# The final part of a two-layer kernel: sums in PSUM on TensorE, weighting and normalising on ScalarE, statistics and gate on VectorE

## The chip, the cores and the metric

The kernel runs on one core of one Trainium2 chip. The metric is the time on the device in microseconds (us) of one execution; it is taken several times, and the median counts. Everything is f32 unless a row says otherwise.

## What is computed

Two layers over x of 4 x 1024 x 128 (batch, time, channels), each `x + s * silu(ffn)`, where `s` is an attention of the normalised x. The change touches only the end of the second layer: the mixture of experts, its layer norm and the gate.

```python
x = x + s * g                        # first layer
xn = _layernorm(x, axis=-1)
s = _L1_attn_ref(xn, W_in, W_out)    # a linear attention by prefix sums
# _L1_ffn_ref: flat = xn as 4096 rows of 128, 8 experts, the best 2 of each row
logits = flat @ router_w.T + router_b
topk_vals, topk_idx = top_k(logits, 2)
topk_w = softmax(topk_vals)
for e in range(8):
    cw = sum(where(topk_idx == e, topk_w, 0), -1)
    y = gelu(flat @ w1[e].T + b1[e]) @ w2[e].T + b2[e]
    out = out + y * cw[:, None]
out = _layernorm(out + flat, ln_w, ln_b)
x = x + s * silu(out)
```

## The kernel before

The 4096 rows are 32 tiles of 128 rows, one row to a partition. In program order the kernel has three parts. The first (to about 450 us) is the first layer and the routing. In the second TensorE, VectorE and ScalarE work through the 32 chunks of the second attention (the recurrence), and between them through 23 passes of the experts: each pass takes 512 gathered rows through one expert and stores the result, without bias and unweighted, to the DRAM buffer `ybuf`. The third, the final part, is what the change rewrites. Each engine runs its own instruction list in order; semaphores that the code waits on by hand are the only order between engines.

The final part has eight rounds (`TAUS`), one for every 128 time steps, and a round has the four tiles of the four batches (`B`), so its tiles are 128x512.

- POOL's `gather(n)` issues eight indirect DMAs, one for each tile and each of its two experts, which fetch 128 rows of `ybuf` into `yg`. Rounds 0 to 4 are issued as soon as the last pass is stored, while the recurrence still runs; those of rounds 5 to 7 stand behind `deviation(0)` to `deviation(2)`.
- TensorE's `bias_terms(n)` turns the weights of the eight experts (`cw`) round with four transposes into `m_ps`; ScalarE's `cw_copy(n)` copies them out (`cwt`); four products with the second bias of the experts go to `d_ps[n % 2]` (which the profile calls `e_ps`).
- VectorE's `combine(n)` adds the residual `xn1_all` and that bias product into `acc`, adds the eight fetched tiles weighted by `rs`, and takes mean and variance of each row (`bn_stats`, `bn_aggr`).
- POOL's `deviation(n)` makes the inverse root of the variance: an add (`L567`) and a power (`L569`).
- VectorE's `gate(n)` normalises (`L1443`), applies `ln_w` and `ln_b`, multiplies by `s1` (half of the attention's result), waits for ScalarE's tanh, completes the SiLU and adds x; the store follows on SP's queue.

VectorE's loop calls `combine(n)` and then `gate(n - 1)`, so the root of round n is taken while the gate of round n - 1 is computed. ScalarE's loop has the tanh of round n and then `cw_copy(n + 2)`.

## Time and profile before

| | us |
|---|---|
| median of 3 runs | 889.66 (888.42 to 891.03) |
| profiled execution, its own time | 887.27 |
| its span in the profile | 885.4 |
| busy in the span: TensorE, VectorE, ScalarE, POOL | 586.2, 660.9, 445.3, 434.3 |

The span runs from the first to the last instruction of the profiled execution; 1.87 us of its own time lie outside. Times below are counted from the span's start. PE is TensorE, PEld its weight loads, DVE VectorE, ACT ScalarE, POOL GpSimd, SPq the queue of SyncE. A row's bracket gives how long the engine sat idle before it and what ended that. "remote" is a releaser that the profile can't name. An f32 product shows as two matmul rows (a count of 2 for one call). The granted clock is a share of 2.4 GHz; 0.50 is 1.2 GHz.

### The profile page before, as it was taken

To read this page: it belongs to the slowest core of one execution; us is meant where nothing else is said; L and a number is where in the kernel's file an instruction comes from. 1 tells how busy PE (TensorE), PEld (TensorE's weight loads), DVE (VectorE), ACT (ScalarE), POOL (GpSimd) and SP (SyncE) were. 2 spreads that over 40 slices of the span, in tenths; PEclk is the share of its full clock that TensorE was granted. 3 is DMA by queue.
4 is the path that set the end of the run, shared out by engine and by line. 5 is a ranking of instruction groups with operands and counts; after the bars stand their busy time and mean duration, and the time that the engine had idled before them with its cause. 6 is when DMAs were issued, how large, how long until landed. Compare 5 with 4: busy or idle time off the path is not lost.

```text
span 885.4 us, 22247 instructions
## 1 busy us (share of the span) xinstructions
PE 586.2 (66%) x7049; PEld 396.1 (45%) x7049; DVE 660.9 (75%) x1711; ACT 445.3 (50%) x1075; POOL 434.3 (49%) x697
## 2 busy tenths in 40 slices
PE   1888887877888888863426777777777776324220
PEld 0455555555555555641113555555555553112110
DVE  4688777777777777755844798989898898616778
ACT  1465555554454555520416787878787783201001
POOL 3144455544445777736752344444444443764721
PEclk9999999999899999985556999999999997655555
DMA  9999999100000000000122133333323311211211
GB/s 244 341 282 286 289 288 287 39 0 0 0 0 11 20 19 18 20 5 27 44 72 65 57 97 97 96 97 97 97 96 97 97 61 42 51 50 33 68 31 36
DMA packets 127372, 80.93 MB, mean 91 GB/s; under 512 B 11832, under 2 KB 118208, under 8 KB 127296
## 3 DMA queue, kind: packets, MB, share of 16 engines
q1 hardware_dynamic: 122160, 70.97, 26.8%
q0 software_dynamic: 5136, 9.02, 3.9%
q8 instruction: 38, 0.62, 0.3%
q14 instruction: 38, 0.31, 0.1%
HBM read 18.85 MB, written 49.55 MB: 77 GB/s over the span
## 4 chain that ended last, share of the span: by engine, by line
PE 33%; DVE 29%; issue 18%; POOL 8%; ACT 5%; another core or an unknown queue 2%; SPq 2%; DVEq 1%; DMA 1%; POOLq 0%; ACTq 0%
PE m_ps L1044 4%; PE e_ps L1056 4%; PE p_ps L921 3%; DVE yts L1389 3%; POOL experts_sb L561 3%; PE y_ps L1007 3%; PE p_ps L1000 2%; PE q_ps L951 2%; DVE pr L1386 2%; POOL xbuf L492 2%; PE q_ps L1008 2%; DVE x_all L1203 2%; DVE pr L1388 1%; ACT vd L635 1%
## 5 line engine op out<-in xcount | busy, mean ns | idle before, releaser
L608 ACT ACTIVATE pexp<-e_ps 128x512 f32<-128x512 f32 x128 | 76.4, 597 | 78.9 <-PE e_ps L867 72.9
L1044 PE MATMUL m_ps<-xs,wb 128*128 128x512 f16 x276 | 80.4, 403 | 19.8 <-issue 18.6
L1139 DVE TENSOR_REDUCE mneg<-m_ps 128x4 bf16<-128x512 f32 x128 | 84.6, 682 | 3.9 <-PE m_ps L834 3.7
L561 POOL DMA_INDIRECT experts_sb<-ybuf,slots x64 | 64.2, 1003 | 32.3 <-issue 18.9
L492 POOL DMA_INDIRECT xbuf<-x,slots x64 | 65.9, 1029 | 16.5 <-issue 16.2
L1016 PE MATMUL p_ps<-eye_sb,yn 128*128 128x128 f32 x32 | 11.6, 363 | 79.0 <-DVE yn L1394 58.2
L635 ACT COPY vd<-p_ps 64x64 f32<-64x64 f32 x128 | 27.0, 211 | 73.1 <-DVE early L1174 70.8
L884 PE MATMUL y_ps<-pexp,vd 128*32 128x128 f32 x512 | 55.6, 287 | 2.9 <-ACT pexp L608 0.8
L519 POOL COPY xs<-xs 128x128 f16<-128x128 f16 x32 | 11.6, 364 | 83.6 <-ACT xs L640 82.4
L1345 DVE TENSOR_SCALAR early<-p_ps 128x256 f32<-128x256 f32 x32 | 13.6, 423 | 51.6 <-ACT vs L682 48.2
L555 POOL TENSOR_TENSOR pexp<-qt,pexp 128x512 f16<-128x512 f32 x24 | 30.4, 1265 | 43.4 <-ACT pexp L728 43.4
L848 PE MATMUL e_ps<-early 128*128 128x256 bf16 x256 | 51.0, 280 | 0.2
L555 POOL TENSOR_TENSOR pexp<-rot,pexp 128x512 f16<-128x512 f32 x24 | 27.8, 1157 | 46.3 <-ACT pexp L728 46.3
L1098 PE MATMUL e_ps<-b_sb,cwt 8*128 8x128 f32 x64 | 16.6, 436 | 49.9 <-ACT cwt L777 49.9
L555 POOL TENSOR_TENSOR vd<-qt,vd 128x512 f16<-128x512 f32 x22 | 27.6, 1255 | 40.1 <-ACT vd L728 40.1
L1369 DVE TENSOR_TENSOR kv<-kv,early 1x720 f32<-1x720 f32 x28 | 44.7, 1595 | 2.7 <-DVE kv L1366 1.2
L1044 PEld LDWEIGHTS m_ps<-xs,wb 128*128 128x128 f16 x276 | 25.8, 102 | 45.1 <-ACT vd L728 11.1
L864 PE MATMUL e_ps<-qt,early 32*64 32x128 f16 x512 | 45.1, 224 | 0.0
L1016 PEld LDWEIGHTS p_ps<-eye_sb,yn 128*128 128x128 f32 x32 | 4.8, 151 | 89.9 <-DVE yn L1394 65.0
L1056 PE MATMUL e_ps<-wb,pexp 128*128 128x128 f16 x576 | 43.5, 230 | 1.3 <-POOL pexp L555 1.3
L1056 PEld LDWEIGHTS e_ps<-wb,pexp 128*128 128x128 f16 x576 | 38.9, 104 | 11.0 <-POOL pexp L555 3.4
L951 PE MATMUL q_ps<-eye_sb,xs 128*128 128x128 f16 x256 | 20.0, 222 | 34.0 <-POOL xs L521 33.7
(223 smaller groups left out, 2112.4 us busy)
## 6 DMA issues: line engine op xcount, KB each, us to landing
xbuf<-zero_sb SPq DMA_DIRECT2D x71, 256.0 KB, 4.0
ybuf<-zero_sb SPq DMA_DIRECT2D x71, 256.0 KB, 3.7
wb<-experts_sb SPq DMA_DIRECT2D x46, 256.0 KB, 2.3
xs<-xbuf SPq DMA_DIRECT2D x23, 256.0 KB, 2.7
ybuf<-vd SPq DMA_DIRECT2D x23, 256.0 KB, 2.2
experts_sb<-in_experts_w SPq DMA_DIRECT2D x8, 512.0 KB, 7.0
x_all<-in_x SPq DMA_DIRECT2D x8, 256.0 KB, 5.5
xbuf<-x,slots POOLq DMA_INDIRECT x64
```

The lines of the kernel that those rows point to most:

```text
L492: nc.gpsimd.indirect_dma_start(xbuf, bass.IndirectOffsetOnAxis(ap=slots[:, k, n:n + 1], axis=0), x16[:, n, :], None).then_inc(s_scattered, 16)
L555: nc.gpsimd.tensor_tensor(hid[i % 2][:, 1, f, :], gel[f], hid[i % 2][:, 0, f, :], ALU.subtract).then_inc(s_low, 1)
L561: nc.gpsimd.indirect_dma_start(yg[:, 2 * (B * n + b) + k, :], None, ybuf, bass.IndirectOffsetOnAxis(ap=slots[:, k, B * n + b:B * n + b + 1 ...
L608: nc.scalar.activation(pexp[:, j, :, :], e_ps[j % 2][:, :, :], ACT.Exp, scale=float(D) ** -0.5).then_inc(exp_ready.sem, 1)
L848: nc.tensor.matmul(ps[:, i, :], pair_sb[:, jp * NG + 2 * gg + i, :], mm_sb[:, n.batch, :], start=i == 0, stop=True, skip_group_check=True)
L864: nc.tensor.matmul(o[:, 0:P], k[:, W:2 * W], q[:, 0:P], start=False, stop=True, skip_group_check=True)
L884: nc.tensor.matmul(o, v[:, 1, :], w[:, 0:P], start=True, stop=True, skip_group_check=True)
L951: last = nc.tensor.transpose(q_ps[:, i, :], xs[:, n.batch, 4 * i:4 * i + 4, :, :].rearrange("p h s d -> p (h s d)"), eye16_sb[:, :])
L1044: last = nc.tensor.matmul(u_ps[f % 2], wb1[:, i % 2, f, a, :], xg16[:, i % 2, b, :], start=k == 0, stop=k == len(PARTS) - 1)
L1056: last = nc.tensor.matmul(d_ps[i % 2][:, b, :], hid[i % 2][:, x, f, b * P:b * P + P], wb2[:, i % 2, f, w, :], start=f == 0 and k == 0, sto ...
L1139: nc.vector.tensor_reduce(mneg[:, n.batch, j // 2, (j % 2) * NG:(j % 2) * NG + NG], m_ps[j % 2][:, :, :], AX.X, ALU.max, negate=True).then ...
L1369: done(nc.vector.tensor_tensor(kv[0:1, c % 2, :], kv[0:1, c % 2, :], carry[0:1, c % B, :], ALU.add), False)
```

## The change

The residual, the bias and the two fetched halves are now summed in PSUM: after the bias products TensorE multiplies the identity by `xn1_all` (128x512) into the same bank, and `mix(n)` adds two more identity products, one for each expert of the rows. ScalarE weights the fetched rows in place before (`weigh_rows`), eight ACTIVATEs, and normalises out of PSUM (`normalise`), four ACTIVATEs with the inverse root as scale and an offset as bias. VectorE's `spread(n)` takes the statistics from PSUM and adds the epsilon, `offset(n)` makes minus the mean times the inverse root. POOL keeps the power (`inverse_root`), and its gathers are issued two rounds ahead instead of five. `GATE` falls from 5 to 4, `y2` becomes double-buffered, `acc` and the epsilon tile go.

```diff
             def gather(n):
-                for b in range(B):
-                    for k in range(2):
-                        nc.gpsimd.indirect_dma_start(yg[:, 2 * (B * n + b) + k, :], None, ybuf,
+                for k in range(2):
+                    for b in range(B):
+                        nc.gpsimd.indirect_dma_start(yg[:, (2 * n + k) * B + b, :], None, ybuf,
                                                      bass.IndirectOffsetOnAxis(ap=slots[:, k, B * n + b:B * n + b + 1], axis=0)).then_inc(s_gathered[n], 16)
-            def deviation(n):
-
-                pool.wait_ge(s_spread, B * (n + 1))
-                nc.gpsimd.tensor_tensor(rstd2[:, n % 2, 0, :], mv2[:, n % 2, :, 1], eps2_sb[:, :], ALU.add).then_inc(s_rstd2, 1)
-                pool.wait_ge(s_rstd2, 2 * n + 1)
-                nc.gpsimd.tensor_tensor(rstd2[:, n % 2, 1, :], rstd2[:, n % 2, 0, :], half_sb[:, 0:1].to_broadcast([P, B]), ALU.pow).then_inc(s_rstd2, 1)
+            def inverse_root(n):
+
+                pool.wait_ge(s_rstd2, 3 * n + 1)
+                nc.gpsimd.tensor_tensor(rstd2[:, n % 2, 0, :], rstd2[:, n % 2, 0, :], half_sb[:, 0:1].to_broadcast([P, B]), ALU.pow).then_inc(s_rstd2, 1)
...
-            for n in range(5):
-                gather(n)
+            gather(0)
+            gather(1)
             for n in range(TAUS):
-                deviation(n)
-                if n + 5 < TAUS:
-                    gather(n + 5)
+                if n + 2 < TAUS:
+                    gather(n + 2)
+                inverse_root(n)
...
             def cw_copy(n):
                 act.wait_ge(s_cw_transposed, n + 1)
-                after(act, s_bias_summed, n - 1)
+                after(act, s_mixed, n - 1)
                 nc.scalar.copy(cwt[:, n % 2, :, :], m_ps[n % 2][0:E, :, :]).then_inc(s_cw_copied, 1)
+
+            def weigh_rows(n):
+
+                act.wait_ge(s_gathered[n], 16 * 2 * B)
+                for k in range(2):
+                    for b in range(B):
+                        t = B * n + b
+                        last = nc.scalar.mul(yg[:, (2 * n + k) * B + b, :], yg[:, (2 * n + k) * B + b, :], rs[:, 7 - k, t:t + 1])
+                    last.then_inc(s_weighed, 1)
+
+            def normalise(n):
+
+                act.wait_ge(s_rstd2, 3 * n + 3)
+                after(act, s_result, n - 1)
+                for b in range(B):
+                    last = nc.scalar.activation(y2[n % 2][:, b, :], d_ps[n % 2][:, b, :], ACT.Identity,
+                                                scale=rstd2[:, n % 2, 0, b:b + 1], bias=rstd2[:, n % 2, 1, b:b + 1])
+                last.then_inc(s_normed2, 1)
+
+            def tangent(n):
+
+                act.wait_ge(s_gate, GATE * n + 2)
+                nc.scalar.activation(e2, y2[n % 2], ACT.Tanh, scale=0.5).then_inc(s_tanh, 1)
             cw_copy(0)
             cw_copy(1)
+            weigh_rows(0)
             for n in range(TAUS):
-                act.wait_ge(s_gate, GATE * n + 3)
-                nc.scalar.activation(e2, y2, ACT.Tanh, scale=0.5).then_inc(s_tanh, 1)
+                if n:
+                    tangent(n - 1)
+                normalise(n)
                 if n + 2 < TAUS:
                     cw_copy(n + 2)
+                if n + 1 < TAUS:
+                    weigh_rows(n + 1)
+            tangent(TAUS - 1)
...
                 pe.wait_ge(s_cw_copied, n + 1)
-                after(pe, s_biased, n - 1)
+                after(pe, s_normed2, n - 1)
                 for b in range(B):
-                    last = nc.tensor.matmul(d_ps[n % 2][:, b, :], cwt[:, n % 2, b, :], b2_sb[:, :], start=True, stop=True)
-                last.then_inc(s_bias_summed, 1)
+                    nc.tensor.matmul(d_ps[n % 2][:, b, :], cwt[:, n % 2, b, :], b2_sb[:, :], start=b == 0, stop=False, skip_group_check=True)
+                nc.tensor.matmul(d_ps[n % 2], eye_sb[:, :], xn1_all[:, B * n:B * n + B, :], start=False, stop=False, skip_group_check=True)
+
+            def mix(n):
+
+                for k in range(2):
+                    pe.wait_ge(s_weighed, 2 * n + k + 1)
+                    last = nc.tensor.matmul(d_ps[n % 2], eye_sb[:, :], yg[:, (2 * n + k) * B:(2 * n + k) * B + B, :], start=False, stop=k == 1,
+                                            skip_group_check=True)
+                last.then_inc(s_mixed, 1)
             pe.wait_ge(s_gelu, 2 * FB * PASSES)
             pe.wait_ge(s_y_copied, PASSES)
+            bias_terms(0)
             for n in range(TAUS):
-                bias_terms(n)
+                if n + 1 < TAUS:
+                    bias_terms(n + 1)
+                mix(n)
...
-            def combine(n):
-
-                a, m = acc[n % 2], mv2[:, n % 2, :, :]
-                dve.wait_ge(s_bias_summed, n + 1)
-                nc.vector.tensor_tensor(a, xn1_all[:, B * n:B * n + B, :], d_ps[n % 2], ALU.add).then_inc(s_biased, 1)
-                dve.wait_ge(s_biased, n + 1)
-                dve.wait_ge(s_gathered[n], 16 * 2 * B)
-                for k in range(2):
-                    for b in range(B):
-                        t = B * n + b
-                        if k:
-                            dve.wait_ge(s_mixed, 2 * B * n + b + 1)
-                        nc.vector.scalar_tensor_tensor(a[:, b, :], yg[:, 2 * t + k, :], rs[:, 7 - k, t:t + 1], a[:, b, :],
-                                                       ALU.mult, ALU.add).then_inc(s_mixed, 1)
+            def spread(n):
+
+                m = mv2[:, n % 2, :, :]
+                dve.wait_ge(s_mixed, n + 1)
                 for b in range(B):
-                    dve.wait_ge(s_mixed, 2 * B * n + B + b + 1)
-                    nc.vector.bn_stats(stats2[:, b, :], a[:, b, :]).then_inc(s_stats2, 1)
+                    nc.vector.bn_stats(stats2[:, b, :], d_ps[n % 2][:, b, :]).then_inc(s_stats2, 1)
                 for b in range(B):
                     dve.wait_ge(s_stats2, B * n + b + 1)
                     nc.vector.bn_aggr(m[:, b, :], stats2[:, b, :]).then_inc(s_spread, 1)
+                dve.wait_ge(s_spread, B * (n + 1))
+                after(dve, s_normed2, n - 1)
+                nc.vector.tensor_scalar(rstd2[:, n % 2, 0, :], m[:, :, 1], 1e-12, None, ALU.add).then_inc(s_rstd2, 1)
+
+            def offset(n):
+
+                dve.wait_ge(s_rstd2, 3 * n + 2)
+                nc.vector.scalar_tensor_tensor(rstd2[:, n % 2, 1, :], mv2[:, n % 2, :, 0], -1.0, rstd2[:, n % 2, 0, :],
+                                               ALU.mult, ALU.mult).then_inc(s_rstd2, 1)
             def gate(n):
                     ins.then_inc(s_gate, 1)
                     dve.wait_ge(s_gate, at[0])
-                a, m, r = acc[n % 2], mv2[:, n % 2, :, :], res[n % 2]
-                dve.wait_ge(s_rstd2, 2 * n + 2)
-                for b in range(B):
-                    last = nc.vector.tensor_scalar(y2[:, b, :], a[:, b, :], m[:, b, 0:1], rstd2[:, n % 2, 1, b:b + 1], ALU.subtract, ALU.mult)
-                done(last)
-                done(nc.vector.tensor_tensor(y2[:, :, :], y2[:, :, :], lnw_sb[:, :].unsqueeze(1).to_broadcast([P, B, C]), ALU.mult))
-                done(nc.vector.tensor_tensor(y2[:, :, :], y2[:, :, :], lnb_sb[:, :].unsqueeze(1).to_broadcast([P, B, C]), ALU.add))
+                y, r = y2[n % 2], res[n % 2]
+                dve.wait_ge(s_normed2, n + 1)
+                done(nc.vector.tensor_tensor(y, y, lnw_sb[:, :].unsqueeze(1).to_broadcast([P, B, C]), ALU.mult))
+                done(nc.vector.tensor_tensor(y, y, lnb_sb[:, :].unsqueeze(1).to_broadcast([P, B, C]), ALU.add))
                 after(dve, s_out[n % 2], 16 * (n // 2))
-                done(nc.vector.tensor_tensor(r, y2[:, :, :], s1_all[:, B * n:B * n + B, :], ALU.mult))
+                done(nc.vector.tensor_tensor(r, y, s1_all[:, B * n:B * n + B, :], ALU.mult))
...
-                combine(n)
+                spread(n)
                 if n:
                     gate(n - 1)
+                offset(n)
             gate(TAUS - 1)
```

VectorE, a whole round in the middle of the final part, before (`xs` and `rot` hold `acc`, `y2`, `e2` and `res`; `e_ps` is `d_ps`):

```order
L1414 TENSOR_TENSOR rot<-xn1_all,e_ps1 128x512
L1422 SCALAR_TENSOR_TENSOR rot<-experts_sb,rs,rot 128x128 x8
L1426 BN_STATS stats2<-rot 128x6 x4
L1429 BN_AGGR mv2<-stats2 128x2 x4
L1443 TENSOR_SCALAR xs<-xs,mv2,rstd2 128x128 x4
L1445 TENSOR_TENSOR xs<-xs,lnw_sb 128x512
L1446 TENSOR_TENSOR xs<-xs,lnb_sb 128x512
L1448 TENSOR_TENSOR xs<-xs,xn1t_all 128x512
L1450 SCALAR_TENSOR_TENSOR xs<-xs 128x512
L1451 TENSOR_TENSOR xs<-xs,x_all 128x512
```

and after (`e_ps` is read by the statistics, `rstd2` holds inverse root and offset):

```order
L1451 BN_STATS stats2<-e_ps1 128x6 x4
L1454 BN_AGGR mv2<-stats2 128x2 x4
L1457 TENSOR_SCALAR rstd2<-mv2 128x4
L1476 TENSOR_TENSOR xs<-xs,lnw_sb 128x512
L1477 TENSOR_TENSOR xs<-xs,lnb_sb 128x512
L1479 TENSOR_TENSOR xs<-xs,xn1t_all 128x512
L1481 SCALAR_TENSOR_TENSOR xs<-xs 128x512
L1482 TENSOR_TENSOR xs<-xs,x_all 128x512
L1462 SCALAR_TENSOR_TENSOR rstd2<-mv2,rstd2 128x4
```

Ten rows are nine; the residual, the eight weighted adds and the four normalising ops are gone, and a second small op of round n stands behind the gate of round n - 1.

TensorE, where the recurrence ends and the final part begins, before (`m_ps` takes the transposed weights, `e_ps` the sums, 0 and 1 being the two buffers):

```order
L1007 MATMUL y_ps<-kv,tri_sb 128x432
L1008 MATMUL q_ps<-kv,tri_sb 128x288
L1016 MATMUL p_ps<-eye_sb,yn 128x128
L1021 MATMUL p_ps<-w_out,ynt 128x128
L1093 MATMUL m_ps0<-eye_sb,cw 8x128 x4
L1098 MATMUL e_ps0<-b2_sb,cwt 128x128 x4
L1093 MATMUL m_ps1<-eye_sb,cw 8x128 x4
L1098 MATMUL e_ps1<-b2_sb,cwt 128x128 x4
```

and after:

```order
L1047 MATMUL p_ps<-w_out,ynt 128x128
L1119 MATMUL m_ps0<-eye_sb,cw 8x128 x4
L1124 MATMUL e_ps0<-b2_sb,cwt 128x128 x4
L1125 MATMUL e_ps0<-xn1_all,eye_sb 128x512
L1119 MATMUL m_ps1<-eye_sb,cw 8x128 x4
L1124 MATMUL e_ps1<-b2_sb,cwt 128x128 x4
L1125 MATMUL e_ps1<-xn1_all,eye_sb 128x512
L1131 MATMUL e_ps0<-experts_sb,eye_sb 128x512 x2
```

The products of round 1 (`m_ps1`, `e_ps1`) stand ahead of the two that complete round 0, and the same holds for each later round: `bias_terms(n + 1)` is ahead of `mix(n)`.

ScalarE at the start of the final part, before and after, between `cw_copy(1)` and round 1 (`experts_sb` is `yg`):

```order
L710 COPY ynt<-p_ps 128x128
L715 ACTIVATE xn1t_all<-p_ps 128x128
L777 COPY cwt<-m_ps0 8x512
L777 COPY cwt<-m_ps1 8x512
L783 ACTIVATE xs<-xs 128x512
```

The rows after:

```order
L775 COPY cwt<-m_ps1 8x512
L783 ACTIVATE experts_sb<-experts_sb,rs 128x128 x8
L791 ACTIVATE xs<-e_ps0,rstd2 128x128 x4
L775 COPY cwt<-m_ps0 8x512
L783 ACTIVATE experts_sb<-experts_sb,rs 128x128 x8
L798 ACTIVATE xs<-xs 128x512
L791 ACTIVATE xs<-e_ps1,rstd2 128x128 x4
```

Behind the normalising of round 0 stand the copy for round 2 and the weighting of round 1, and the tanh of round 0 (`L798`) behind both.

POOL, behind the last pass of the experts, before and then after:

```order
L555 TENSOR_TENSOR pexp<-qt,pexp 128x512 x2
L561 DMA experts_sb<-ybuf,slots 128x128 x40
L567 TENSOR_TENSOR rstd2<-mv2,eps2_sb 128x4
L569 TENSOR_TENSOR rstd2<-rstd2,half_sb 128x4
L561 DMA experts_sb<-ybuf,slots 128x128 x8
```

The rows after:

```order
L555 TENSOR_TENSOR pexp<-qt,pexp 128x512 x2
L561 DMA experts_sb<-ybuf,slots 128x128 x24
L567 TENSOR_TENSOR rstd2<-rstd2,half_sb 128x4
L561 DMA experts_sb<-ybuf,slots 128x128 x8
L567 TENSOR_TENSOR rstd2<-rstd2,half_sb 128x4
```

Forty gathers ahead of the first root are 24, and eight stand behind each root up to that of round 4.

## Rows read from the trace of the kernel before

**Rows 1.** Timeline, a late round: start us, duration us, engine, line, operation, tiles.

```profile
862.55 0.87 DVE L1426 BATCH_NORM_STATS2 stats<-xs 128x6 f32<-128x128 f32 x4
...
863.34 0.36 DVE L1429 BATCH_NORM_AGGREGATE mv<-stats 128x2 f32<-128x6 f32 x4
...
863.61 1.08 DVE L1443 TENSOR_SCALAR xs<-rot,mv,rstd 128x128 f32<-128x128 f32 x4
...
864.73 0.69 DVE L1445 TENSOR_TENSOR xs<-xs,lnw_sb 128x512 f32<-128x512 f32 x1
...
867.65 0.69 DVE L1451 TENSOR_TENSOR rot<-rot,x_all 128x512 f32<-128x512 f32 x1
...
869.44 0.69 DVE L1414 TENSOR_TENSOR rot<-xn_all,e_ps 128x512 f32<-128x512 f32 x1 [1.10 <-PE e_ps L1098]
...
870.17 2.19 DVE L1422 SCALAR_TENSOR_TENSOR rot<-experts_sb,rs,rot 128x128 f32<-128x128 f32 x8
...
872.27 0.87 DVE L1426 BATCH_NORM_STATS2 stats<-rot 128x6 f32<-128x128 f32 x4
```

**Rows 2.** Timeline, POOL between the first two roots of the final part.

```profile
806.96 1.05 POOL L569 TENSOR_TENSOR rstd<-rstd,half_sb 128x4 f32<-128x4 f32 x1
...
808.20 1.03 POOL L561 DMA_INDIRECT experts_sb<-ybuf,slots  x1 [0.19 <-issue]
...
818.76 1.04 POOL L569 TENSOR_TENSOR rstd<-rstd,half_sb 128x4 f32<-128x4 f32 x1
```

**Rows 3.** Source view of the gather's line: durations ns minimum, median, maximum.

```profile
L561 POOL DMA_INDIRECT experts_sb<-ybuf,slots x64: 943/947/1423, 743.4 to 841.8; - x64
```

**Rows 4.** Timeline, TensorE's f32 products in the recurrence and in round 0.

```profile
721.70 0.94 PE L1007 MATMUL y_ps<-kv,tri_sb 128*128 128x432 f32 x2
...
756.83 1.65 PE L1007 MATMUL y_ps<-kv,tri_sb 128*128 128x432 f32 x2
...
758.27 1.17 PE L1008 MATMUL q_ps<-kv,tri_sb 128*128 128x288 f32 x2
...
800.41 2.07 PE L1098 MATMUL e_ps<-b_sb,cwt 8*128 8x128 f32 x8 [4.08 <-ACT cwt L777]
...
802.42 1.01 PE L1093 MATMUL m_ps<-eye_sb,cw 128*8 128x128 f32 x4
```

**Rows 5.** Windows: length, busy PE, PEld, DVE, ACT, POOL, clock, DMA share, GB/s.

```profile
750.00:755.00 5.00, 1.72 (x4) 0.55 (x2) 3.49 (x9) 1.99 (x5) 3.78 (x5) 0.84 0.25 56
...
755.00:760.00 5.00, 4.23 (x9) 2.46 (x9) 4.46 (x9) 0.54 (x2) 3.79 (x4) 0.50 0.21 54
...
800.00:810.00 10.00, 6.03 (x24) 4.25 (x24) 7.31 (x30) 0.94 (x2) 2.75 (x4) 0.50 0.01 2
...
860.00:870.00 10.00, 2.70 (x11) 1.91 (x9) 8.68 (x27) 1.09 (x2) 1.22 (x2) 0.50 0.12 36
```

**Rows 6.** Timeline, ScalarE's polynomials of one chunk.

```profile
752.51 0.42 ACT L689 ACTIVATE poly<-early 128x256 f32<-128x256 f32 x1 [0.49 <-issue]
...
752.96 0.51 ACT L691 ACTIVATE poly<-poly,shift 128x256 f32<-128x256 f32 x1
...
753.38 0.49 ACT L692 ACTIVATE poly<-poly,shift 128x256 f32<-128x256 f32 x1
```

**Rows 7.** Timeline, the end of the recurrence and the start of round 0.

```profile
773.21 0.61 DVE L1386 TENSOR_TENSOR pr<-early,y_ps 128x432 f32<-128x432 f32 x1 [2.64 <-remote]
...
783.02 1.17 PE L1008 MATMUL q_ps<-kv,tri_sb 128*128 128x288 f32 x2
...
790.74 0.60 DVE L1386 TENSOR_TENSOR pr<-early,y_ps 128x432 f32<-128x432 f32 x1 [11.71 <-remote]
...
798.34 0.28 ACT L715 ACTIVATE xn1t_all<-p_ps 128x128 f32<-128x128 f32 x1 [3.70 <-remote]
...
799.78 0.57 ACT L777 COPY cwt<-m_ps 8x512 f32<-8x512 f32 x1 [1.17 <-remote]
```

**Rows 8.** Timeline, the last operation on VectorE.

```profile
882.03 0.69 DVE L1451 TENSOR_TENSOR rot<-rot,x_all 128x512 f32<-128x512 f32 x1
```

More of the change, by code:

```diff
@@ L49 @@
 BLOCKS = PASSES - 1 + E * E - 2 * B * T // SLOT + 1
-GATE = 5
+GATE = 4
 assert LEAD + PASSES < NT
@@ L230, in program @@
         rstd2 = sb("rstd2", [P, 2, 2, B])
-        eps2_sb = sb("eps2_sb", [P, B])
         m_ps = [bank(f"m_ps{i}", [P, NG, P]) for i in range(2)]
@@ L245, in program @@
         last_sb = early[:, 0:2 * ORD * SW].rearrange("p (b w) -> p b w", b=2)
-        y2, e2, res0, acc0 = (xs[:, i, :, :, :].rearrange("p h s d -> p (h s d)").bitcast(F32).rearrange("p (b c) -> p b c", b=B)
+        y2, e2, res0, y3 = (xs[:, i, :, :, :].rearrange("p h s d -> p (h s d)").bitcast(F32).rearrange("p (b c) -> p b c", b=B)
                               for i in range(4))
@@ L261, in program @@
         w16 = experts_sb[:, :, :].bitcast(F16).rearrange("p k (s c) -> p k s c", s=2)
-        res1, acc1 = (gel[i].rearrange("p (b c) -> p b c", b=B) for i in range(2))
-        res, acc = [res0, res1], [acc0, acc1]
+        res1 = gel[0].rearrange("p (b c) -> p b c", b=B)
+        res, y2 = [res0, res1], [y2, y3]
         yg = experts_sb
@@ L373, in program @@
         s_outs = sem("s_outs")
-        s_biased = sem("s_biased")
+        s_weighed = sem("s_weighed")
+        s_normed2 = sem("s_normed2")
         s_mixed = sem("s_mixed")
@@ L1338, in weights_of_two @@
                 link(nc.vector.tensor_tensor(cw[:, :, :], rt[:, 0, :, :], rt[:, 1, :, :], ALU.add))
-                link(nc.vector.memset(eps2_sb[:, :], 1e-12))
             def clip(c):
```

## Prediction

> **What bounds the kernel now.** I read the page first, then the chain, then the last 90 us row by row, because the change touches nothing ahead of them except what POOL issues. The reader should see three things there. A round of the final part (one of eight, 4 x 128 rows each) is VectorE's: from one `bn_stats` to the next it takes 9.72 us, and the only wait that VectorE shows in it is 1.10 us for the bias product [rows 1]; in 860 to 870 us VectorE is busy 8.68 of 10 us and TensorE 2.70 [rows 5]. Second, the rounds are not chained through the other engines: while VectorE combines round n, POOL takes the root of round n and VectorE works on the gate of round n-1. Third, the three rounds between which POOL still issues a gather are longer: from one power on POOL to the next 11.80 us pass [rows 2], since eight indirect DMAs stand between. Each has a median of 0.95 us [rows 3]; with their issue gaps eight take 11.80 less the power's 1.05 and some 0.3 for the small add, 10.4. TensorE is at its lower level, 0.50, in the rounds [rows 5].
>
> **The change: what VectorE loses.** Per round: one add of 128x512 (0.69), eight weighted adds (2.19) and four normalising ops (1.08) [rows 1], with gaps about 4.2 us. What stays is `bn_stats` and `bn_aggr` (862.55 to 863.70, 1.15), a small add (0.2, as POOL's by the same size, no row of VectorE's own), the five ops of the gate (864.73 to 868.34, 3.6) and the offset (0.2). That is 5.2 us of work in place of 9.7. Were VectorE still the bound, the kernel would gain. It isn't, for the new order closes a ring.
>
> **The ring.** VectorE's new order is `spread(n)`, `gate(n-1)`, `offset(n)`. ScalarE's `normalise(n)` waits for `offset(n)`; behind it on ScalarE stand `cw_copy(n+2)` and `weigh_rows(n+1)`; on TensorE `bias_terms(n+2)` stands ahead of `mix(n+1)` and waits for that copy; and `spread(n+1)` waits for `mix(n+1)`. Nothing of a round overlaps the next but the root, which hides beside the gate, and the weighting, which hides beside the bias block. The terms, one after the other:
> - `spread`: 1.15 + 0.2 and a hand-over, 1.4.
> - `gate(n-1)`: 3.6. It needs the tanh, which runs on ScalarE beside the multiplication by s1 as before.
> - `offset`: 0.2.
> - `normalise`: four ACTIVATEs of 128x128 that read two per-partition operands. There is no such row. One of 128x256 without such an operand takes 0.42, one with a bias operand 0.51, and those follow one another every 0.42 [rows 6]. Without half of the columns and with a second operand at 0.09 I take 0.4 each: 1.6, with hand-over 1.65. Bounds: 1.1 (four at the 0.28 of the 128x128 copy by 0.5, `L715` [rows 7]) and 2.0 (four at 0.51).
> - `cw_copy`: 0.57 [rows 7], with hand-over 0.6.
> - TensorE: bias block, identity times residual, identity times the two weighted halves. Bias: 800.41 to the next start at 802.42, 2.0 [rows 4]. A 128x512 f32 product has no row here at the lower level; the 128x432 one starts its successor after 1.44 (756.83 to 758.27) [rows 4], so 512 columns cost 1.44 x 512/432 = 1.7, and three of them 5.1. With 0.2 for the end of the last: 7.35.
>
> Sum: 1.4 + 3.6 + 0.2 + 1.65 + 0.6 + 7.35 = 14.8 us a round, against 9.7.
>
> At the higher level the 128x432 product took 0.94 rather than 1.65 [rows 4], so TensorE's term would be about 3.8 and the ring 11.2. These are the two ends. Which level holds? In the recurrence just ahead, blocks of four and more microseconds of f32 products were paid at the lower level: at 756.83 the row is 1.65, and the stretch 755 to 760 is granted 0.50 with TensorE busy 4.23 of 5 us. But 750 to 755, right behind such a block, is granted 0.84: the level rose when the work was over [rows 5]. In 800 to 810, with 6.03 of 10 us busy, it stayed at 0.50. The new block is longer than those, so its last part may run at the higher level in some rounds. I take the lower level less 0.5 us a round: 14.25.
>
> The Trainium skill ("TensorE: Matmul & The Clock Gate", section "Why this matters for your kernels") advises to keep TensorE busy without a break, so that it gets out of its slow level; by that rule one unbroken block a round might reach the high level, and the ring would tend to 11.2. The trace agrees only in part, with 0.84 behind one block and 0.50 in the next.
>
> **POOL.** Forty gathers are issued ahead of the first root today, 24 after the change; so 40 rather than 24 stand between roots, eight ahead of each of `inverse_root(1)` to `inverse_root(5)`. From power to power that is 11.8 us [rows 2], one small add less. At a ring of 14.25 POOL is ready before it is asked, and costs nothing. If the ring fell to 11.2, POOL at 11.8 would be the bound for five rounds: a floor under any gain. The rows of round n+1 are asked for a full round after their issue, so the gathers' landing is covered.
>
> **The sum.** TensorE's first bias matmul stands at 800.41 [rows 4], and I leave all ahead of it alone. Until the first sum is complete: bias 2.0, residual 1.7, the transposes of round 1 1.0 (802.42) [rows 4], copy and hand-overs 0.65, bias 2.0, residual 1.7, mix 3.4, end 0.2, less 0.5 = 12.15: 812.6. Round 0 has no gate, so the root shows (1.05 [rows 2], with hand-over 1.1): 1.4 + 1.1 + 0.2 + 1.65 + 0.6 + 7.35 - 0.5 = 11.8: 824.4. Five full rounds of 14.25: 895.6. The last has no copy and no bias block; after `normalise(6)` four weightings (0.3 each, 1.2), two products (3.4) and the end: 1.4 + 3.6 + 0.2 + 1.65 + 4.8 = 11.65: 907.3. Then spread, gate(6), offset, normalise and gate(7): 10.45: 917.7. Before, the last op on VectorE ends at 882.03 + 0.69 = 882.72 [rows 8], and the store behind it is the same. So +35.0 us on the profiled execution's 887.27: **922 us**. That execution is 0.27% under the median of the runs shown (889.66), and about 0.3% is what a measurement of this kernel can tell from no change.
>
> **Rivals.**
> - *High clock, POOL the bound.* With TensorE's 11.8 of the first 12.65 halved the first sum is there after 6.75 (807.2), its root 2.5 later (809.7); five times 11.8 to the sixth root, 868.7; then offset, normalise, copy and 3.8 of TensorE to 875.0; the last sum 1.4 + 3.6 + 0.2 + 1.65, eight weightings 2.4 and half of the products 1.05 later (885.3); and 10.45 to the end: 895.7, that is +13.0, 900 us. For it: the unbroken block. Against it: the 0.50 of 800 to 810. Chance 0.15.
> - *Not slower: the late stretch ahead of the rounds shrinks.* Between 770 and 800 us engines run late with nothing in the profile to name: VectorE waits 2.64 and 11.71 us, the second until 6.55 us after TensorE's row ended (783.02 + 1.17), and ScalarE 3.70 [rows 7]. That is some 12.9 us, beside which POOL issues gathers; 16 of these are moved away. If they are the cause, the sum gives 909, and with the high clock 900 - 13 = 887, no change. It decides the sign only from a ring of about 11.5 us downwards, 2.7 a round less than summed, where the eight rounds lose less than 12.9. Against it: the gathers from 743.4 on [rows 3] and the later ones at 808 run beside undisturbed work. Chance 0.12, of which 0.06 reaches the old time or less.
> - *The change's aim comes true: VectorE stays the bound.* Then five rounds would go at POOL's 11.8 from the first root (812.6 + 2.5) to 874.1, two at 5.2 to 884.5, and offset, normalise and gate 5.45 to the end: 890, +7, 895 us. For it: VectorE loses 4.2 us a round. Against it: the waits of the ring, which the code orders one after the other. Chance 0.03.
> - *Dearer than the sum.* Statistics that read PSUM, ACTIVATEs at the upper bound (four at 0.5, eight at 0.4), no help from the clock: up to 1 us a round, 930. Chance 0.15.
>
> **How the numbers follow.** My forecast, the ring with TensorE mostly slow, 914 to 928 us, has 0.55. The range is 899 to 931: it holds the forecast, the upper part of the high-clock case and the shrunken stretch without it, and leaves out below what needs two of them at once. Faster by over 0.3%: 0.03; within: 0.03; slower: 0.94, all other cases.
>
> **What will show it.** In the profile after, `bn_stats` of one round should follow the last in 13.5 to 15 us, with VectorE waiting most for the second product of `mix` and for `normalise`'s result; TensorE idle between its blocks; ScalarE's `normalise` waiting for the offset; POOL's powers hidden beside the gate, with POOL waiting for `spread` after its gathers. The first `bn_stats` should stand near 812, not 805. The prediction is wrong if the rounds follow at 11.8 with the root last (POOL), if the granted clock in the blocks is near 1, or if the first bias matmul stands well ahead of 800.

## Result and the profile after

| | before | after |
|---|---|---|
| median time, us | 889.69 (887.51 to 891.84, 10 runs) | 906.90 (901.62 to 911.43, 10 runs) |
| profiled execution's span, us | 885.4 | 905.2 |
| first bias product of the final part on TensorE | 800.41 | 787.57 |
| first sum (`bn_stats` of round 0) | 805.45 | 800.79 |
| a full round | 9.72 | 13.67 |

The change made the kernel slower: ratio 1.0201, 95% interval 1.0170 to 1.0232. That is 17.2 us in the medians and 19.8 in the profiled executions (905.2 against 885.4), on which 35.0 were forecast. The rounds cost about what was forecast, but the first bias product stands 12.84 us earlier.

A round of the kernel after, from the timeline (start us, us, engine, line, operation, and the idle time before it with what ended it):

```profile
867.22 0.89 DVE L1451 BATCH_NORM_STATS2 stats<-e_ps 128x6 f32<-128x128 f32 x4 [8.71 <-issue]
...
868.43 0.17 DVE L1457 TENSOR_SCALAR rstd<-mv 128x4 f32<-128x4 f32 x1
868.50 0.69 DVE L1476 TENSOR_TENSOR xs<-xs,lnw_sb 128x512 f32<-128x512 f32 x1
868.69 1.40 POOL L567 TENSOR_TENSOR rstd<-rstd,half_sb 128x4 f32<-128x4 f32 x1 [1.84 <-DVE rstd L1457]
...
872.02 0.16 DVE L1462 SCALAR_TENSOR_TENSOR rstd<-mv,rstd 128x4 f32<-128x4 f32 x1
...
872.21 1.50 ACT L791 ACTIVATE xs<-e_ps,rstd 128x128 f32<-128x128 f32 x4 [1.63 <-DVE rstd L1462]
873.60 0.56 ACT L775 COPY cwt<-m_ps 8x512 f32<-8x512 f32 x1
874.06 2.44 ACT L783 ACTIVATE experts_sb<-experts_sb,rs 128x128 f32<-128x128 f32 x8
...
874.21 2.07 PE L1124 MATMUL e_ps<-b_sb,cwt 8*128 8x128 f32 x8 [6.58 <-ACT cwt L775]
...
876.21 2.08 PE L1125 MATMUL e_ps<-xn_all,eye_sb 128*128 128x512 f32 x2
...
878.08 2.77 PE L1131 MATMUL e_ps<-experts_sb,eye_sb 128*128 128x512 f32 x4
...
880.89 0.89 DVE L1451 BATCH_NORM_STATS2 stats<-e_ps 128x6 f32<-128x128 f32 x4 [8.71 <-PE e_ps L1131]
```

Read it downwards: apart from POOL's power, which is hidden beside the gate, each step starts where the one that it waits for ends. VectorE, which in the round of [rows 1] had one wait of 1.10 us, now idles 8.71 of 13.67 us. TensorE idles 6.58 us ahead of its bias products, until ScalarE's copy. POOL's power, still 1.05 us in [rows 2], takes 1.40 beside the gate but ends at 870.09, ahead of the offset at 872.02. The waits of the final part (785 to 905 us; total us, times, longest) name the ring:

```profile
POOL rstd L567 <- DVE rstd L1457: 51.9, 7, 21.8
ACT xs L798 <- DVE xs L1477: 50.0, 8, 7.3
DVE stats L1451 <- PE e_ps L1131: 49.3, 5, 16.4
...
PE e_ps L1124 <- ACT cwt L775: 38.3, 8, 6.6
ACT xs L791 <- DVE rstd L1462: 19.5, 8, 8.1
```

VectorE waits for TensorE, TensorE for ScalarE, ScalarE for VectorE, and POOL for VectorE. No engine is full. The windows answer to [rows 5] (length, busy PE, PEld, DVE, ACT, POOL, clock, DMA share, GB/s):

```profile
800.00:810.00 10.00, 5.97 (x16) 3.34 (x15) 1.51 (x10) 4.29 (x13) 6.04 (x7) 0.67 0.09 26
860.00:870.00 10.00, 7.08 (x18) 3.87 (x18) 2.67 (x12) 2.89 (x11) 6.63 (x7) 0.69 0.21 52
```

VectorE fell from 8.68 to 2.67 us busy of 10, TensorE rose from 2.70 to 7.08, and the clock is 0.67 and 0.69 rather than 0.50: the four products of the sum, at the end of TensorE's block, took 2.77 us above and 3.62 in round 0 (797.03), so part of them runs at the higher level in the later rounds. The gathers' median is 954 ns, against 947 in [rows 3].

The end of the recurrence, where [rows 7] had VectorE wait 2.64 and 11.71 us for nothing that the profile names, in the timeline of after:

```profile
769.58 0.29 DVE L1430 TENSOR_TENSOR yn<-yts,dn 128x128 f32<-128x128 f32 x1
774.06 0.60 DVE L1422 TENSOR_TENSOR pr<-early,y_ps 128x432 f32<-128x432 f32 x1
...
781.40 0.60 DVE L1422 TENSOR_TENSOR pr<-early,y_ps 128x432 f32<-128x432 f32 x1 [4.37 <-PE q_ps L1034]
...
787.57 2.07 PE L1124 MATMUL e_ps<-b_sb,cwt 8*128 8x128 f32 x8 [0.66 <-ACT cwt L775]
```

Here chunks 30 and 31 follow without a "remote" wait. From the division of chunk 29 (the `yn` row, 769.58) to the first bias product pass 18.0 us. In the kernel before the same row stands at

```profile
764.06 0.29 DVE L1394 TENSOR_TENSOR yn<-yts,dn 128x128 f32<-128x128 f32 x1
```

and the first bias product at 800.41 [rows 4], 36.35 us behind it. This distance is used below as the measure of the **late stretch**; it is free of how late the execution as a whole stands at that point. So 18.36 us went from the stretch; the first bias product is only 12.84 us earlier because this execution reached chunk 29 5.52 us later than the one before. That offset is chance as far as the traces tell: in the thirteen of them chunk 29 stands anywhere from 764.06 to 769.87.

### The profile page after: what moved, and what is told of

It is laid out like the page before. It is cut to its first block, busy times and chain, and to the rows that moved or that the text cites. A ratio compares the mean times of both kernels' runs of the same rounds, so it can differ in the third digit from the quotient of the medians.

```text
span 905.2 us, 22346 instructions
## 1 busy us (share of the span) xinstructions
PE 628.1 (69%) x7097; PEld 413.0 (46%) x7097; DVE 631.9 (70%) x1622; ACT 475.9 (53%) x1171; POOL 435.1 (48%) x689
## 4 chain that ended last, share of the span: by engine, by line
PE 38%; DVE 27%; issue 20%; ACT 6%; POOL 5%; SPq 2%; DVEq 1%; DMA 1%; POOLq 0%; ACTq 0%
PE m_ps L1070 4%; PE e_ps L1082 4%; PE p_ps L947 3%; DVE yts L1425 3%; PE y_ps L1033 3%; PE p_ps L1026 3%; PE q_ps L977 2%; PE q_ps L1034 2%; DVE pr L1422 2%; PE e_ps L1131 2%; POOL xbuf L492 2%; DVE x_all L1240 2%; DVE pr L1424 1%; ACT vd L633 1%; PE p_ps L1047 1%
## 5 line engine op out<-in xcount | busy, mean ns | idle before, releaser
L1070 PE MATMUL m_ps<-xs,wb 128*128 128x512 f16 x276 | 80.4, 403 | 19.8 <-issue 18.6
L1451 DVE BATCH_NORM_STATS2 stats<-e_ps 128x6 f32<-128x128 f32 x32 | 7.1, 286 | 75.6 <-PE e_ps L1131 49.3
L1042 PE MATMUL p_ps<-eye_sb,yn 128*128 128x128 f32 x32 | 11.5, 359 | 64.2 <-DVE yn L1430 52.4
L1381 DVE TENSOR_SCALAR early<-p_ps 128x256 f32<-128x256 f32 x32 | 13.6, 423 | 52.1 <-ACT vs L680 48.1
```

The lines of the kernel that those rows point to most:

```text
L1070: last = nc.tensor.matmul(u_ps[f % 2], wb1[:, i % 2, f, a, :], xg16[:, i % 2, b, :], start=k == 0, stop=k == len(PARTS) - 1)
```

## Experiments

Two questions: is the late stretch of before due to the gathers that POOL issues beside it, and is the ring a matter of order? "G" in the expectations is the theory that the gathers make the stretch; "N", its rival, that they don't.

### 1. The gathers back ahead of the first root, in the kernel after

```
-            gather(0)
-            gather(1)
+            for n in range(5):
+                gather(n)
             for n in range(TAUS):
-                if n + 2 < TAUS:
-                    gather(n + 2)
                 inverse_root(n)
+                if n + 5 < TAUS:
+                    gather(n + 5)
```

> The changed kernel, with the gathers of five rounds issued ahead of the first root as in the kernel before (40 instead of 24). Ring theory: POOL is not the bound, so the rounds stay at 13.7 us from one set of statistics to the next. Theory G (the gathers that run beside the end of the recurrence make its late stretch): from the end of the attention's chunk 29 to the first bias product it takes about 36 us as before, not 18 as after, and the time is 907 + 15 to 18, some 923 us. Theory N (the late stretch has another cause): 18 us again, 907 us.

Measured: 920.78 us, ratio to before 1.0325 (1.0294 to 1.0356). The late stretch, from the timeline:

```profile
769.87 0.29 DVE L1430 TENSOR_TENSOR yn<-yts,dn 128x128 f32<-128x128 f32 x1
...
773.08 1.17 PE L1034 MATMUL q_ps<-kv,tri_sb 128*128 128x288 f32 x2
...
777.60 0.60 DVE L1422 TENSOR_TENSOR pr<-early,y_ps 128x432 f32<-128x432 f32 x1 [3.19 <-remote]
...
781.03 0.24 DVE L1427 TENSOR_SCALAR dn<-yts 128x16 f32<-128x16 f32 x1 [1.09 <-issue]
...
783.83 0.29 DVE L1430 TENSOR_TENSOR yn<-yts,dn 128x128 f32<-128x128 f32 x1 [1.83 <-remote]
...
796.53 0.60 DVE L1422 TENSOR_TENSOR pr<-early,y_ps 128x432 f32<-128x432 f32 x1 [12.41 <-remote]
...
804.13 0.28 ACT L713 ACTIVATE xn1t_all<-p_ps 128x128 f32<-128x128 f32 x1 [3.80 <-remote]
...
806.21 2.07 PE L1124 MATMUL e_ps<-b_sb,cwt 8*128 8x128 f32 x8 [4.17 <-ACT cwt L775]
```

The stretch of before is back: 769.87 to 806.21, 36.34 us against 36.35. VectorE starts 3.35 us after TensorE's row has ended (774.25), and even VectorE operations that only follow one another on VectorE stand 1.09 and 1.83 us apart. The operations themselves all but keep their length: 0.60 us for the 128x432 row, 0.24 for the `dn` row that takes 0.17 undisturbed. The later rounds, behind whose roots no gathers stand here, took 13.6 us, close to the 13.67 of after, so POOL's gathers do not set the ring's pace.

### 2. Fewer gathers ahead, in the kernel before

```
-            for n in range(5):
-                gather(n)
+            gather(0)
+            gather(1)
             for n in range(TAUS):
+                if n + 2 < TAUS:
+                    gather(n + 2)
                 deviation(n)
-                if n + 5 < TAUS:
-                    gather(n + 5)
```

> The kernel before, with the gathers issued as in the changed one (24 ahead of the first root, eight ahead of each of five roots). Theory G: the late stretch goes (18 us instead of 36), and five rounds go at POOL's 12 instead of three, which costs some 5: 890 - 18 + 5 = 877 us. Theory N: only the cost of the rounds shows, about 895 us.

Measured: 882.25 us, ratio 0.9888 (0.9835 to 0.9941): one piece of the change, alone, makes the old kernel faster. It is nearer to theory G than to N, but 5 us above the 877 that G gave: the late stretch fell to 23.66 us and not to 18. Chunk 30 still had a "remote" wait of 3.16 us, chunk 31 none. The last four rounds take 12.0 to 12.1 us, at POOL's pace as in [rows 2], and VectorE waits for the root (timeline):

```profile
833.14 1.03 POOL L569 TENSOR_TENSOR rstd<-rstd,half_sb 128x4 f32<-128x4 f32 x1
834.21 1.25 DVE L1443 TENSOR_SCALAR xs<-rot,mv,rstd 128x128 f32<-128x128 f32 x4 [2.13 <-POOL rstd L569]
```

### 3. The gate out of the ring

```
                 spread(n)
+                offset(n)
                 if n:
                     gate(n - 1)
-                offset(n)
```

and on ScalarE `tangent(n - 1)` goes behind `weigh_rows(n + 1)`.

> The changed kernel, with offset(n) ahead of gate(n-1) on VectorE and the tanh of round n-1 behind the weighting on ScalarE, so that the gate (3.6 us) leaves the ring and the root (1.25 with hand-overs) enters it. Ring theory: the ring falls from 13.7 to 11.4 us, and POOL, with eight gathers and a power of 11.6 to 11.8, becomes the bound for five rounds: the statistics follow at 11.4 to 11.8, 907 - 12 to 14, about 894 us. Rival (TensorE's block alone sets the pace, the gate costs nothing): 13.7 and 907 us.

Measured: 895.61 us, ratio 1.0068 (1.0026 to 1.0109). The rounds, by VectorE's `bn_stats` and the four products of the sum in the timeline:

```profile
848.19 0.89 DVE L1451 BATCH_NORM_STATS2 stats<-e_ps 128x6 f32<-128x128 f32 x4 [2.39 <-PE e_ps L1131]
...
856.99 3.62 PE L1131 MATMUL e_ps<-experts_sb,eye_sb 128*128 128x512 f32 x4
...
860.64 0.89 DVE L1451 BATCH_NORM_STATS2 stats<-e_ps 128x6 f32<-128x128 f32 x4 [3.12 <-issue]
...
869.23 2.85 PE L1131 MATMUL e_ps<-experts_sb,eye_sb 128*128 128x512 f32 x4
...
872.12 0.89 DVE L1451 BATCH_NORM_STATS2 stats<-e_ps 128x6 f32<-128x128 f32 x4 [2.42 <-PE e_ps L1131]
```

12.45 and 11.48 us, by turns, in place of 13.67. The gate was in the ring. It gave back 1.2 to 2.2 us of its 3.5, for two reasons. The root, which hid beside the gate, now stands in the ring in its place; with that a ring of 11.4 was expected, and a round gives 11.48. And TensorE's products of the sum take 3.62 us in every other round, and 2.85 to 2.90 in the rounds between, which is most of the 0.97 us by which the two kinds of round differ. POOL's gathers, expected as the bound, held the power up by 0.2 us at most (849.86 for statistics that began at 848.19, against 862.11 for 860.64).

### 4. The kernel before once more

> The kernel before once more, unchanged, for a second trace of the end of its recurrence. Theory G: the same late stretch, about 36 us from the end of chunk 29 to the first bias product. Theory N, if it is a matter of the single execution: another length, and a time that goes with it.

Measured, one run: 890.95 us, the late stretch 36.16 us. So the stretch of before is no accident of one execution.

### 5. The same 24 gathers, started later

```
+            pool.wait_ge(s_s1_copied, 29)
             gather(0)
             gather(1)
```

> The kernel after, but POOL waits ahead of its first gather until chunk 28 of the attention is done (near 763 us rather than 749), so that the same 24 gathers now stand beside chunks 29 to 31. Theory P (the place: gathers in flight beside the last two chunks make them late): chunk 30 and 31 run late again, 25 to 36 us from the row of chunk 29 to the first bias product rather than 18.0, and 914 to 925 us. Rival C (the count: only gathers behind the 24th do it): 18 to 24 us, 902 to 912. The rounds stay at 13.7 us in both.

Measured: 911.10 us, ratio 1.0233 (1.0191 to 1.0274). POOL's first gather stands at 762.34. From the timeline:

```profile
785.72 2.07 PE L1125 MATMUL e_ps<-b_sb,cwt 8*128 8x128 f32 x8 [0.66 <-issue]
...
789.58 1.06 PE L1120 MATMUL m_ps<-eye_sb,cw 128*8 128x128 f32 x4
...
796.53 0.57 ACT L776 COPY cwt<-m_ps 8x512 f32<-8x512 f32 x1 [10.87 <-remote]
...
804.26 0.89 DVE L1452 BATCH_NORM_STATS2 stats<-e_ps 128x6 f32<-128x128 f32 x4 [21.60 <-PE e_ps L1132]
```

Chunks 30 and 31 run undisturbed beside gathers (17.56 us to the first bias product). The disturbance comes behind them: ScalarE's copy starts 5.89 us after TensorE's transposes have ended (790.64), and the first sum takes 18.5 us from the first bias product rather than 13.2. So it isn't the place in the program (theory P falls): it moved with the gathers. The time and the stretch fit rival C better, but not its reason, for there were no more than 24 gathers here either.

### 6. The kernel before with a pause of POOL

```
-            for n in range(5):
+            for n in range(3):
                 gather(n)
+            pool.wait_ge(s_s1_copied, NT)
+            for i in range(24, 34):
+                fetch(i)
             for n in range(TAUS):
                 deviation(n)
-                if n + 5 < TAUS:
-                    gather(n + 5)
+                for i in range(34 + 6 * n, min(40 + 6 * n, 2 * NT)):
+                    fetch(i)
```

(`fetch(i)` is the gather of one of the 64 tiles.)

> The kernel before with 24 gathers ahead, a pause of POOL until chunk 31 is done, ten gathers there and six behind each of the first five roots. If the gathers beside the last two chunks are the cause of the late stretch, and POOL's eight gathers a root the cause of the three long rounds: 18 to 24 us from chunk 29 to the first bias product, then rounds of 9.7 throughout (POOL needs 1.25 x 6 + 1.6 = 9.1), the first round some 2 us longer for a late root, 864 to 874 us. If the late stretch has another cause: 877 to 885.

Measured: 875.57 us, ratio 0.9817 (0.9765 to 0.9870). Late stretch 23.73; rounds of 9.7 from the third on. It lies 1.6 above the expected range; the first root waited until POOL's ten gathers were out (803.55), and the third `bn_stats` came 12.87 after the second.

### 7. The ring opened

On ScalarE the rows are weighted two rounds ahead and `normalise(n)` stands ahead of `tangent(n - 1)`. TensorE and VectorE:

```
-            bias_terms(0)
             for n in range(TAUS):
-                if n + 1 < TAUS:
-                    bias_terms(n + 1)
+                bias_terms(n)
                 mix(n)
...
                 spread(n)
+                offset(n)
                 if n:
                     gate(n - 1)
-                offset(n)
```

POOL: 24 gathers ahead, 12 behind chunk 31, then 5, 5, 5, 6, 7.

> The kernel after with its ring opened: weighting two rounds ahead on ScalarE, bias terms right ahead of their own sum on TensorE, the gate behind the offset on VectorE; 24 gathers ahead, 12 in a pause behind the last chunk, then 5 to 7 a root. Theory R (the order of the work, a ring through four engines, costs the time; no engine is full): rounds fall from 13.7 to 7.8 to 9, set by TensorE (transposes, bias, residual and two products, 7.6 to 8.3 at the low clock) or by POOL's gathers; first sum some 9 us behind the first bias product; 857 to 872 us. Rival W (the work that moved onto TensorE and ScalarE is itself too slow): rounds of 10 us and more, 880 us and more.

Measured: 877.96 us, ratio 0.9875 (0.9832 to 0.9919), between the two expectations. Rounds fell to 6.2 to 10.7 us, but for one of 12.9. What sets them is seen on POOL (timeline, its powers):

```profile
819.36 1.04 POOL L572 TENSOR_TENSOR rstd<-rstd,half_sb 128x4 f32<-128x4 f32 x1 [1.16 <-DVE rstd L1464]
827.51 1.04 POOL L572 TENSOR_TENSOR rstd<-rstd,half_sb 128x4 f32<-128x4 f32 x1
836.93 1.04 POOL L572 TENSOR_TENSOR rstd<-rstd,half_sb 128x4 f32<-128x4 f32 x1
847.63 1.04 POOL L572 TENSOR_TENSOR rstd<-rstd,half_sb 128x4 f32<-128x4 f32 x1
```

Three of the four waited for nothing: five, six and seven gathers lie between them, and the rounds follow at 8.1, 9.4 and 10.7. With the order mended and the gathers divided otherwise the kernel is 28.9 us faster than after (906.90), although its late stretch was 23.73 us rather than 17.99. In the rounds behind gathers POOL, one gather every 1.26 us or so, is now the bound; the last round, without any, took 8.9, with TensorE's sum at 3.62. A round of 6.2 us shows that the work moved to TensorE and ScalarE was not what made the rounds long (rival W falls); its order was. Against the kernel before with a similar division of the gathers (875.57, experiment 6), though, the opened ring shows no gain.

### 8. TensorE's order alone

```
             for n in range(TAUS):
+                mix(n)
                 if n + 1 < TAUS:
                     bias_terms(n + 1)
-                mix(n)
```

and on ScalarE `weigh_rows(n + 1)` ahead of `cw_copy(n + 2)`, and `weigh_rows(0)` ahead of `cw_copy(1)`.

> The kernel after with one piece of order changed: TensorE issues the bias terms of round n+1 behind the sum of round n rather than ahead of it, and ScalarE weights the rows of round n+1 ahead of the copy for round n+2. The gate stays in the ring. Theory R: the bias block (transposes, bias, residual, copy) leaves the ring; what stays is 1.28 + 3.6 + 0.16 + 1.5 + weighting 2.44 + last product 1.7 and hand-overs = 10.8 to 11.2, so POOL's 11.8 a root is the bound for five rounds; the first sum is there some 8.5 us behind the first bias product rather than 13.2; 886 to 896 us. Rival W (TensorE's time itself, wherever it stands): rounds stay above 13 us and 900 us or more.

Measured: 892.67 us, ratio 1.0037 (1.0013 to 1.0060). First sum 7.62 us behind the first bias product, rounds of 11.8. One round of the timeline:

```profile
854.07 0.89 DVE L1451 BATCH_NORM_STATS2 stats<-e_ps 128x6 f32<-128x128 f32 x4 [6.57 <-PE e_ps L1131]
...
855.55 2.07 PE L1124 MATMUL e_ps<-b_sb,cwt 8*128 8x128 f32 x8 [0.66 <-issue]
...
859.35 1.51 ACT L791 ACTIVATE xs<-e_ps,rstd 128x128 f32<-128x128 f32 x4 [1.92 <-DVE rstd L1462]
860.74 2.44 ACT L783 ACTIVATE experts_sb<-experts_sb,rs 128x128 f32<-128x128 f32 x8
...
862.07 3.78 PE L1131 MATMUL e_ps<-experts_sb,eye_sb 128*128 128x512 f32 x4 [2.44 <-ACT experts_sb L783]
...
865.89 0.89 DVE L1451 BATCH_NORM_STATS2 stats<-e_ps 128x6 f32<-128x128 f32 x4 [6.57 <-PE e_ps L1131]
```

TensorE's bias block now lies beside VectorE's gate, and a change of order on two engines takes back 14.2 of the 17.2 us. POOL's 11.8 a root paces it, as expected, but only just: VectorE's offset waits 0.20 us for the power (859.15), and the last round, without gathers, still took 11.5, not 10.8 to 11.2. In the round shown the sum's products took 3.78, where after has 2.77: they ran at the lower level. The windows show it (columns as above):

```profile
850.00:855.00 5.00, 4.64 (x8) 1.65 (x8) 0.93 (x6) 1.44 (x6) 3.82 (x4) 0.50 0.17 52
855.00:860.00 5.00, 4.08 (x10) 2.28 (x10) 3.94 (x11) 1.78 (x4) 3.67 (x3) 0.50 0.15 44
```

### 9 to 11. How many gathers in a row

Three more divisions of the 64 gathers: the opened ring with 20 ahead of the pause; the kernel before with 16 ahead of the pause; the kernel before with 24 ahead, no pause, and six or seven behind a root. The second, as an edit of the kernel before:

```
-            for n in range(5):
-                gather(n)
+            for i in range(16):
+                fetch(i)
+            pool.wait_ge(s_s1_copied, NT)
+            for i in range(16, 26):
+                fetch(i)
+            upto = [26, 33, 40, 46, 52, 58, 64, 64, 64]
             for n in range(TAUS):
                 deviation(n)
-                if n + 5 < TAUS:
-                    gather(n + 5)
+                for i in range(upto[n], upto[n + 1]):
+                    fetch(i)
```

> The opened ring with POOL's gathers cut otherwise: 20 ahead, 10 behind chunk 31, then 6, 6, 6, 8, 8 behind the roots. In the run with 24 and 12, engines were late at the end of each unbroken row of gathers (3.35 us and wider gaps between dependent VectorE operations in chunk 30; the second to third sum 12.9 us apart) and the first root waited for POOL. If the lateness belongs to the end of a long row of gathers: 18 to 20 us from chunk 29 to the first bias product, and 862 to 872 us with rounds of 8.4 to 8.8 set by POOL (1.25 x 6 + 1.25), the two with eight at 11.3. If it doesn't: 874 to 880.

> The kernel before with 16 gathers ahead of POOL's pause, ten behind chunk 31, then 7, 7, 6, 6, 6, 6 behind the roots. Theory L (engines are late only near the end of a long row of gathers, from about the 20th): chunk 30 isn't late, 17.5 to 19 us from the row of chunk 29 to the first bias product, rounds of 9.7 (10.4 where seven gathers stand), 867 to 872 us. Theory T (the place in the program, whatever POOL did ahead): 22 to 24 us and 872 to 876.

> The kernel before with 24 gathers ahead, no pause, then 7, 7, 7, 7, 6, 6 behind the roots, so that the first root finds POOL free. Against the same kernel with eight behind each of five roots (882.25) it takes away only POOL's 11.8 a round: chunk 30 late by some 5 us as there, rounds of 9.7 to 10.4 in place of 12.1, 871 to 876 us. If POOL's gathers were not what paced those rounds: 880 and more.

Measured: 879.15 (ratio 0.9884, 0.9843 to 0.9926), **873.14 (0.9804, 0.9769 to 0.9839)** and 877.87 (0.9851, 0.9812 to 0.9890). None has the time that its main theory gave. The first lies in the range of the other case (874 to 880), the second 1.1 us above that of theory L and within that of T, the third between its two. For one thing, seven gathers and a root took up to 10.99 us of POOL's time and eight 11.95, more than I counted. In the third, three rounds go at 9.7 where experiment 2 had 9.7, 9.7 and 12.1, and the later ones, behind seven or six gathers each, take 11.4 to 11.8 against 12.0 to 12.1: POOL did pace them. In the opened ring (experiment 9) the second sum came late too: VectorE waited 5.02 us ("remote") ahead of it at 803.30, behind 10 gathers, a power and four more. So lateness does not belong to the row ahead of the recurrence's end alone. With 16 ahead, that end is undisturbed (timeline), which is theory L's stretch (17.61, within its 17.5 to 19) though not its time:

```profile
767.20 0.29 DVE L1397 TENSOR_TENSOR yn<-yts,dn 128x128 f32<-128x128 f32 x1
771.68 0.60 DVE L1389 TENSOR_TENSOR pr<-early,y_ps 128x432 f32<-128x432 f32 x1
...
778.73 0.60 DVE L1389 TENSOR_TENSOR pr<-early,y_ps 128x432 f32<-128x432 f32 x1 [4.08 <-PE q_ps L1011]
...
784.81 2.07 PE L1101 MATMUL e_ps<-b_sb,cwt 8*128 8x128 f32 x8 [0.66 <-ACT cwt L780]
```

The profiled executions together, by the gathers that POOL issues before the first bias product or its pause (experiment 5, with 17.56, has a line of its own, as its row starts later and only 19 of its 24 gathers precede the first bias product):

| gathers in a row | from chunk 29 to the first bias product, us |
|---|---|
| 16 | 17.61 |
| 20 | 21.18 |
| 24 | 17.99 (after), 20.73, 23.66, 23.72, 23.73, 23.73, 23.85 |
| 40 | 36.16, 36.34, 36.35 |
| 24, started beside chunk 29 | 17.56 |

With 16 the stretch is undisturbed and with 40 it is at its longest, but 24 are not always the same: in the five cases of 23.66 to 23.85 the row began 20.6 to 20.7 us ahead of chunk 29's division, in the other two 20.2 (17.99) and 19.6 (20.73). When a row begins to disturb can be read off twice: TensorE's row that VectorE took up late ended at 774.25 in experiment 1, 25.1 us after the first gather (749.17), and at 790.64 in experiment 5, where ScalarE took it up late, 28.3 us after it (762.34). That time isn't a rule, for in after VectorE took chunk 31's row up on time at 781.40, 32.0 us after the first gather (749.37). Why after was spared isn't shown, and 17.99 rather than 23.7 may be luck. What is shown is that the lateness is absent with 16 gathers in a row and longest with 40, and that it goes where they go, so that it isn't a matter of the place in the program.

The fastest of all is the kernel before with nothing changed but POOL's order (873.14, with 16 ahead; the 875.57 of experiment 6 can't be told from it): it beats both kernels.

## Why the prediction was right or wrong

The last operation was forecast to end at 917.7 and ended at 902.53 (901.84 + 0.69). The difference of 15.2 us, step by step (each measured step from the profiled execution):

| step | forecast, us | measured, us | difference |
|---|---|---|---|
| first bias product at | 800.41 | 787.57 | -12.84 |
| to the first sum | 12.19 | 13.22 | +1.03 |
| round 0 | 11.8 | 11.62 | -0.18 |
| five full rounds | 71.25 | 68.48 | -2.77 |
| last round | 11.65 | 11.52 | -0.13 |
| end | 10.45 | 10.12 | -0.33 |

**The step that failed** is the one in the sum where "I leave all ahead of it alone". The change moves 16 gathers from ahead of the first root to behind it, and with them 18.36 us of lateness went from the end of the recurrence; experiment 1 put the gathers back and had the 36.3 us again. The prediction named its own sign of being wrong, a first bias matmul well ahead of 800, and it stands at 787.57. I had priced this as a rival (12.9 us, 909 us in all) and gave it 0.12, arguing that gathers from 743.4 on and at 808 run beside undisturbed work. That argument looked at gathers early in their row; the lateness comes only behind many of them (experiments 1, 2, 5 and the table). So the ring and the rival came true together, and the time lies outside the 914 to 928 of the ring alone and inside the whole range (899 to 931) only because that held the rival too. That 909 is 0.2% from the 906.9 measured is in part luck: 12.9 is the sum of three waits, while the stretch lost 18.36 us, and 5.52 of these were made up for by a later arrival at chunk 29.

**The ring** was right in kind, and experiments 3, 7 and 8 open it at the gate, throughout, and at the bias block. Its terms, by the round shown above:

| term | forecast | measured |
|---|---|---|
| spread | 1.4 | 1.28 (867.22 to 868.50) |
| gate | 3.6 | 3.52 (to 872.02) |
| offset | 0.2 | 0.19 |
| normalise | 1.65 | 1.39 until the copy starts |
| copy | 0.6 | 0.61 |
| TensorE | 6.85 | 6.68 (874.21 to 880.89) |
| sum | 14.3 (carried as 14.25) | 13.67 |

The largest miss in proportion is the normalising: four take 1.50 in all, where I took 1.6, and the copy starts before they are over. That `bn_stats` reads PSUM costs 0.02 (0.89 against 0.87). Of the 1.03 us too little for the first sum, 0.5 are what I took off for the higher level, which came only in later rounds (the first `mix` took 3.62), and 0.34 the two residual blocks, which start their successor after 1.87 rather than 1.7.

**The clock.** I allowed it half a microsecond a round, and it gave somewhat more: the sum's four products took 2.77 rather than 3.62, which is 0.85. The Trainium skill ("TensorE: Matmul & The Clock Gate", section "Why this matters for your kernels") asks for TensorE kept busy without a break. The trace of after agrees in part: in the round shown the block runs without a break from 874.21 on, and its last products were the fast ones, while those of round 0 took 3.62. In experiment 8 TensorE was busy 4.64 and 4.08 us of 5 in 850 to 860 us, with one break of 0.66 ahead of 855.55, and was granted 0.50 throughout. So to be busy most of the time was not enough there.

**POOL** was rightly off the path: its power hid beside the gate, and it waited 1.8 to 2.0 us for `spread` in the rounds of 13.67. The floor of 11.8 that I named for a faster ring showed itself in experiment 8, and a like pace (12.0 to 12.1) in experiment 2.

**What stays open** is why a long row of gathers makes other engines' signals late. TensorE, VectorE and ScalarE are all concerned; the operations all but keep their length, and what grows is the time from one operation's end to its follower's start. Whether the issuing on POOL or the transfers do it wasn't separated. A late fetch of instructions doesn't show as the cause: the two queues that the profile calls instruction moved one packet each in 745 to 760 us of before, and none in 760 to 800. The Trainium skill ("Trainium Architecture — The Big Picture", section "What this means for kernel authors") says that VectorE and GpSimd share a port to SBUF that one of them holds at a time. By itself that doesn't account for these rows, as ScalarE is neither of the two: its copy started 5.89 us after TensorE's transposes had ended in experiment 5. Nor is "a long row" the whole rule: with 16 ahead (experiment 10) POOL issued from 783.9 us on, with only powers between, and no "remote" wait showed up to 830, while the opened ring of experiment 9 had them at 803 and 807. What sets the two apart wasn't tried.

## What to carry to other kernels

Before work is spread over more engines, write down who waits for whom through one round: one full engine at 9.72 us was replaced by three engines in a circle at 13.67, and a change of order on two engines gave back 14.2 of the 17.2 us that the kernel had lost. When an edit moves the DMAs that one queue issues, price the place they leave as well as the place they go to. A wait that the profile puts down to nothing by name deserves an experiment with the traffic beside it: here the division of the gathers that it led to was worth 2% of the whole kernel.
